# Retention by a Gram matrix: scores from the untransformed context, values computed two stages earlier

## What was changed

Scores are (x Wh)(c Wh)^T = x (Wh Wh^T) c^T. The new kernel computes the Gram matrix of each head's weights once, in the cross attention, and holds it in SBUF (pg.gram). A head then makes qT from the Gram matrix and xnT, and takes the scores against cT, the context as loaded, without a kT. The values are matmuls of cT with Wh, which give token rows directly, without transposes: those of heads 2 and 3 are computed in the cross attention, stored to DRAM (vals) and loaded with their head, and those of heads 0 and 1 are computed in the layernorm, into SBUF. In the cross attention 6 MB of the 8 MB of clearing stores are issued behind the stores of the values. The layernorm loads the context of heads 0 and 1 ahead of its third batch, and uses the space of wg in place of a buffer of its own. The loops over heads are unrolled on TensorE, VectorE and GpSimd.

```diff
@@ -20,6 +20,7 @@
...
+HV = 2
@@ -75,6 +76,8 @@
...
+        self.gram = self.sb(ctx, "gram", [P, NH * HD])
+        self.wh = self.sb(ctx, "wh", [P, HV, HD])
@@ -124,6 +127,9 @@
...
+        wh, whT = sb("wh", [P, NH - HV, HD]), sb("whT", [P, NH, HD])
+        cT = [sb(f"cT{i}", [P, T]) for i in range(NH - HV)]
+        v_out = mask[:, 0:2, :]
@@ -164,6 +170,13 @@
...
+        VALUES = (NH - HV) * TB
@@ -180,12 +193,27 @@
                 for b in range(B):
                     sp.dma_start(c[:, TB * b:TB * b + TB, :],
                                  pg.dram["context"][b].rearrange("(n p) d -> p n d", p=P)).then_inc(c_in[b], 16)
+                sp.dma_start(pg.wh[:], pg.dram["wh"][:, 0:HV, :]).then_inc(wh_in, 16)
+                sp.dma_start(wh[:], pg.dram["wh"][:, HV:NH, :]).then_inc(wh_in, 16)
+                sp.dma_start(whT[:], pg.dram["whT"]).then_inc(wh_in, 16)
+                for i in range(NH - HV):
+                    sp.dma_start(cT[i][:], pg.dram["contextT"][HV + i]).then_inc(cT_in[i], 16)
                 for layer in range(2):
                     sp.dma_start(pg.dram[f"list{layer}"], pg.dram[f"unused{layer}"]).then_inc(listed, 16)
                 sp.wait_ge(zeroed, 1)
-                for e in range(2):
-                    for n in range(NT):
-                        sp.dma_start(pg.dram[f"total0_{e}"][n * P:(n + 1) * P, :], zeros[:]).then_inc(listed, 16)
+
+                def clear(tiles):
+                    for e in range(2):
+                        for n in tiles:
+                            sp.dma_start(pg.dram[f"total0_{e}"][n * P:(n + 1) * P, :], zeros[:]).then_inc(listed, 16)
+
+                clear(range(TB))
+                for g in range(VALUES):
+                    sp.wait_ge(value_copied, g + 1)
+                    sp.dma_start(pg.dram["vals"][g // TB, :, g % TB, :], v_out[:, g % 2, :]).then_inc(value_stored[g % 2], 16)
+                clear(range(TB, NT))
+                for i in range(2):
+                    sp.wait_ge(value_stored[i], 8 * VALUES)
                 sp.wait_ge(listed, 32 + 32 * NT)
             @block.gpsimd
@@ -233,10 +261,23 @@
                     nc.scalar.activation(tb[:, i % 3, :], src, ACT.Copy, scale=s)
                     nc.scalar.activation(t[:, i % 3, :], src, ACT.Copy, scale=s).then_inc(scaled, 1)
+                def copy_values(g):
+                    act.wait_ge(valued, g + 1)
+                    if g < 2:
+                        act.wait_ge(masked, NT)
+                    else:
+                        act.wait_ge(value_stored[g % 2], 16 * (g // 2))
+                    nc.scalar.copy(v_out[:, g % 2, :], bank[4 + g % TB][:]).then_inc(value_copied, 1)
+
+                act.wait_ge(gram_ready, 1)
+                nc.scalar.copy(pg.gram[:], bank[4][:]).then_inc(gram_copied, 1)
                 act.wait_ge(scale_ready, 1)
                 for b in range(B):
                     four = slice(TB * b, TB * b + TB)
                     multiply_scale(2 * b, c[:, four, :].rearrange("p n d -> p (n d)"), scale[:, 1:2])
+                    if b:
+                        for g in range(2 * b - 2, 2 * b if b < B - 1 else VALUES):
+                            copy_values(g)
                     multiply_scale(2 * b + 1, xh[:, four, :].rearrange("p n d -> p (n d)"), scale[:, 0:1])
                     if b:
                         copies(b - 1)
@@ -345,21 +386,41 @@
                                                 start=(k == 0), stop=(k == KC - 1))
                     last.then_inc(product, 1)
+                def values(i):
+                    pe.wait_ge(cT_in[i], 16)
+                    for t in range(TB):
+                        g = i * TB + t
+                        if g >= TB:
+                            pe.wait_ge(value_copied, g - TB + 1)
+                        for b in range(B):
+                            last = nc.tensor.matmul(bank[4 + t][:, b * HD:(b + 1) * HD],
+                                                    cT[i][:, b * S + t * P:b * S + (t + 1) * P], wh[:, i, :],
+                                                    start=True, stop=True)
+                        last.then_inc(valued, 1)
+
+                pe.wait_ge(wh_in, 48)
+                for h in range(NH):
+                    last = nc.tensor.matmul(bank[4][:, h * HD:(h + 1) * HD], whT[:, h, :], whT[:, h, :], start=True,
+                                            stop=True)
+                last.then_inc(gram_ready, 1)
+                pe.wait_ge(gram_copied, 1)
+                values(0)
                 for n in range(NT):
                     if n % TB == 0 and n:
                         multiply(n - 1)
+                        if n == (B - 2) * TB:
+                            values(1)
                     turn(n)
                     if n % TB:
                         multiply(n - 1)
                 multiply(NT - 1)
-def layernorm(pg, name, routed, spare, preload):
+def layernorm(pg, name, routed, first, spare, heads):
     nc, x, bank = pg.nc, pg.x, pg.bank
     with ExitStack() as ctx:
         xh = pg.sb(ctx, name + "_normed", [P, 4, D])
-        y = pg.sb(ctx, name + "_routed", [P, 2, TB, D])
@@ -376,6 +437,9 @@
...
+        VALUES = HV * TB
+        woven = [range(3 * b, min(3 * b + 3, VALUES)) for b in range(B)]
         with nc.Block() as block:
             @block.gpsimd
@@ -383,7 +447,7 @@
                 for n in range(NT):
                     b = n // TB
                     pool.wait_ge(fetched[b][0], 16)
-                    nc.gpsimd.tensor_tensor(x[:, n, :], x[:, n, :], y[:, b % 2, n % TB, :], ALU.add
+                    nc.gpsimd.tensor_tensor(x[:, n, :], x[:, n, :], first[b % 2][:, n % TB, :], ALU.add
                                             ).then_inc(first_summed, 1)
             @block.vector
@@ -431,6 +495,9 @@
                 for b in range(B):
                     normalise(b)
                     copies(b)
+                    for g in woven[b]:
+                        act.wait_ge(valued, g + 1)
+                        nc.scalar.copy(heads.vals[g // TB][:, g % TB, :], bank[4 + g % TB][:]).then_inc(heads.value_ready, 1)
             @block.tensor
             def _(pe):
@@ -442,16 +509,31 @@
                         last = nc.tensor.transpose(bank[n % 4][:, k * P:(k + 1) * P], xh[:, n % 4, k * P:(k + 1) * P],
                                                    pg.ident)
                     last.then_inc(turned, 1)
+                    for g in woven[n // TB] if n % TB == TB - 1 else ():
+                        h, t = g // TB, g % TB
+                        if t == 0:
+                            pe.wait_ge(heads.cT_in[h], 16)
+                        if g >= TB:
+                            pe.wait_ge(heads.value_ready, g - TB + 1)
+                        for b in range(B):
+                            last = nc.tensor.matmul(bank[4 + t][:, b * HD:(b + 1) * HD],
+                                                    heads.cT[h][:, b * S + t * P:b * S + (t + 1) * P], pg.wh[:, h, :],
+                                                    start=True, stop=True)
+                        last.then_inc(valued, 1)
             @block.sync
             def _(sp):
                 for b in range(B):
                     if b >= 2:
                         sp.wait_ge(summed, TB * (b - 1))
-                    for e, to in enumerate((y[:, b % 2], spare[:, TB * b:TB * b + TB, :])):
+                    if b == 2:
+                        for h in range(HV):
+                            heads.load_context(sp, h)
+                    for e, to in enumerate((first[b % 2], spare[:, TB * b:TB * b + TB, :])):
                         sp.dma_start(to, routed[e][b * S:(b + 1) * S, :].rearrange("(n p) d -> p n d", p=P)
                                      ).then_inc(fetched[b][e], 16)
-                preload(sp)
+                for h in range(HV):
+                    heads.load_decay(sp, h)
 class Shared:
@@ -1784,20 +1866,22 @@
         self.w = pg.sb(ctx, "rt_w", [P, KC // 2, D])
         self.halves = [(name, parts, slice(k, k + KC // 2)) for name, parts in (("wg", self.wg), ("wo", self.wo))
                        for k in (0, KC // 2)]
-        self.wh = [pg.sb(ctx, f"rt_wh{i}", [P, HD]) for i in range(2)]
+        self.vals = [pg.sb(ctx, f"rt_vals{i}", [P, TB, B * HD]) for i in range(2)]
         self.cT = [pg.sb(ctx, f"rt_cT{i}", [P, T]) for i in range(2)]
         self.decay = [pg.sb(ctx, f"rt_decay{i}", [P, TB, S]) for i in range(2)]
-        self.head_in = [pg.sem(f"rt_head_in{i}") for i in range(2)]
-
-    def load(self, sp, h, i):
-        dram = self.pg.dram
-        sp.dma_start(self.wh[i][:], dram["wh"][h]).then_inc(self.head_in[i], 16)
-        sp.dma_start(self.cT[i][:], dram["contextT"][h]).then_inc(self.head_in[i], 16)
-        sp.dma_start(self.decay[i][:], dram["decay"][h]).then_inc(self.head_in[i], 16)
-
-    def preload(self, sp):
-        self.load(sp, 0, 0)
-        self.load(sp, 1, 1)
```

(105 more changed lines are left out.)

## What the kernel has to compute

```python
def _L1_xattn_ref(x, k, v, Wh, wg_w, wo_w, gn_gamma, gn_beta):   # k = v = ctx_2048
    Q = jnp.einsum('bshd,hde->bshe', xh, Wh)
    K = jnp.einsum('bshd,hde->bshe', kh, Wh)
    V = jnp.einsum('bshd,hde->bshe', vh, Wh)
    scores = jnp.einsum('bshe,bthe->bhst', Q, K) / jnp.sqrt(jnp.float32(hd))
    Dn = _decay_masks(h, s)
    masked = scores * Dn[None, :, :, :]
    A = jnp.maximum(jnp.abs(masked.sum(axis=0)), 1.0)
    O = jnp.einsum('hst,bthe->bshe', A, V).reshape(b, s, dim)
    ...
x = x + _L0_xattn_ref(_layernorm(x, axis=-1), ctx_2048, mask_Bx1xS2_ff0)
x = x + _L0_ffn_ref(_layernorm(x, axis=-1), ...)
x = x + _L1_xattn_ref(_layernorm(x, axis=-1), ctx_2048, ctx_2048, ...)
x = x + _L1_ffn_ref(_layernorm(x, axis=-1), ...)
```

## Baseline

| | |
|---|---|
| time, median of 3 runs | 1654.49 us (1652.21 to 1656.41) |
| the profiled execution's own time | 1649.46 us |
| span of the profiled execution | 1647.7 us |
| mean granted TensorE clock | 0.935 |
| busy: PE, PEld | 1346.8 us (82%), 808.7 us (49%) |
| busy: DVE, ACT, POOL | 513.0, 404.3, 649.0 us |
| DMA | 273.29 MB, mean 166 GB/s |

### Its profile

How to read it: one execution, slowest core, us unless ns; L and a number is a source line. 1 busy time by engine, 2 the same in 40 slices (tenths; PEclk the granted TensorE clock), 3 DMA queues, 4 the chain that set the end, 5 groups by cost and what they waited for, 6 DMA issues and landing times. The chain is left out here.

```text
span 1647.7 us, 18950 instructions
## 1 busy us (share of the span) xinstructions
PE 1346.8 (82%) x5735; PEld 808.7 (49%) x5735; DVE 513.0 (31%) x1356; ACT 404.3 (25%) x688; POOL 649.0 (39%) x611
## 2 busy tenths in 40 slices
PE   0147999599999999990699899789659999999996
PEld 0026776254554545540455577556325555555553
DVE  7875773011111111114410466465401111111110
ACT  3632321011111111111534111223013333233331
POOL 4320577333333333324330334036514555445443
PEclk9977999799999999995899899789869999999998
DMA  9106410299999999964430000652175555555543
GB/s 377 69 1 260 153 61 1 74 337 381 362 380 367 370 385 362 387 205 161 167 144 0 13 1 1 275 154 76 39 192 94 92 101 95 92 97 92 98 77 45
DMA packets 91021, 273.29 MB, mean 166 GB/s; under 512 B 26780, under 2 KB 29596, under 8 KB 77360
## 3 DMA queue, kind: packets, MB, share of 16 engines
q1 hardware_dynamic: 60448, 217.90, 35.2%
q0 software_dynamic: 30496, 54.43, 17.7%
HBM read 223.91 MB, written 52.64 MB: 168 GB/s over the span
## 5 line engine op out<-in xcount | busy, mean ns | idle before, releaser
L1682 PE MATMUL bank<-e_gate_up,x_res 128*128 x632 | 221.3, 494 | 0.8 <-ACT x_res L1728 0.8
L1643 POOL DMA_INDIRECT out<-x_res,e_entries x79 | 124.4, 1574 | 215.3 <-ACT x_res L1740 146.1
L1411 POOL DMA_INDIRECT total<-e_y,e_targets x64 | 91.8, 1435 | 193.8 <-ACT e_y L1507 184.0
L1702 PE MATMUL bank<-e_down,x_res 96*128 x316 | 152.5, 606 | 14.5 <-DMA e_down<-in_down 13.9
L1456 PE MATMUL bank<-e_gate_up,e_xT 128*64 128x352 f32 x1024 | 159.4, 464 | 0.7 <-ACT e_xT L1498 0.7
L499 PE MATMUL bank<-r_xnT,s_gate_up 128*128 128x256 f32 (+2 forms) x640 | 150.8, 395 | 7.3 <-DVE x_res L531 7.3
L1682 PEld LDWEIGHTS bank<-e_gate_up,x_res 128*128 128x128 f32 x632 | 116.0, 194 | 65.9 <-issue 4.7
L499 PEld LDWEIGHTS bank<-r_xnT,s_gate_up 128*128 128x128 f32 (+2 forms) x640 | 114.9, 183 | 39.1 <-issue 12.0
L508 PE MATMUL bank<-s_down,s_hT 128*128 128x512 f32 (+2 forms) x256 | 122.1, 618 | 10.2 <-DVE s_hT L526 10.2
L624 POOL DMA_INDIRECT list<-r_entries,r_slots x96 | 94.9, 988 | 87.9 <-DVE r_entries L847 59.8
L1456 PEld LDWEIGHTS bank<-e_gate_up,e_xT 128*64 128x64 f32 x1024 | 79.8, 138 | 82.8 <-issue 56.9
(11 more groups left out here) (274 smaller groups left out, 1853.5 us busy)
## 6 DMA issues: line engine op xcount, KB each, us to landing
e_gate_up<-in_gate_up SPq DMA_DIRECT2D x64, 1408.0 KB, 9.3
e_down<-in_down SPq DMA_DIRECT2D x32, 1024.0 KB, 12.5
e_down_rest<-in_down_rest SPq DMA_DIRECT2D x32, 384.0 KB, 14.0
e_gate_up<-in_gate_up SPq DMA_DIRECT2D x16, 768.0 KB, 16.3
total<-xa_zeros SPq DMA_DIRECT2D x32, 256.0 KB, 8.8
rows<-r_normed SPq DMA_DIRECT2D x32, 256.0 KB, 3.0
e_down<-in_down SPq DMA_DIRECT2D x16, 384.0 KB, 14.0
x_res<-in_x SPq DMA_DIRECT2D x4, 1024.0 KB, 9.0
```

The lines of the kernel that those rows point to most:

```text
L1411: nc.gpsimd.indirect_dma_start(out=dram[f"total0_{e}"], out_offset=bass.IndirectOffsetOnAxis(ap=targets[i][:, e:e + 1], axis=0), in_=y[i][ ...
L1643: nc.gpsimd.indirect_dma_start(out=total, out_offset=bass.IndirectOffsetOnAxis(ap=entries[:, j, 0:1], axis=0), in_=y[j % 2], in_offset=Non ...
L1682: last = nc.tensor.matmul(bank[j % 2][:, 0:2 * W], xT[j % 2][:, k, :], gate_up[:, bass.ds(e * (KC * 2 * W) + k * 2 * W, 2 * W)], start=(k ...
L1702: last = nc.tensor.matmul(bank[6 + j % 2][:], hT[0:w, c, :], down[:, bass.ds(e * (NP * D) + c * D, D)], start=(c == 0), stop=(c == NP - 1))
```

## Expected

TensorE was taken to set the pace inside the retention heads. 21.3 us saved there, less 4.5 us in the layernorm and 5.5 us in the cross attention, left 11.3 us saved: 1643 us, range 1633 to 1652 us.

## Timing with the edit

Change in run time: -1.2%.

| | before | after |
|---|---|---|
| time, median | 1655.45 us (1652.21 to 1657.54, 4 runs) | 1635.16 us (1632.29 to 1642.20, 4 runs) |
| ratio | | 0.9884, 95% interval 0.9858 to 0.9910 |
| time of the profiled execution | 1649.46 us | 1642.20 us |
| its span | 1647.7 us | 1640.3 us |

A forecast was written before the change was run, and what follows sets the result against it.

The forecast's parts named there:

- 21.3 us saved in the heads: Retention heads: one projection and the transposes leave TensorE's path, 5.3 us a head and 21.3 us for four.
- 4.5 us lost in the layernorm: Layernorm: value copies delay the square roots VectorE waits for; three batches overrun, hardly at full clock; 4.5 us taken.
- 5.5 us in the cross attention: End of the cross attention: late value copies, then clearing stores landing after 124 us, lengthen the stage by 5.5 us.
- a head loses one projection and the transposes: Each retention head: a 3.44 us projection and 1.91 us of transposes go, 5.3 us; the 0.97 us wait stays.
- ScalarE's value copies in front of the square root: Layernorm: 3.7 us for three groups and their last copy before the root; at half clock batches overrun 2 to 2.5 us.
- the late values: Cross attention: the second four value groups start about 101.5 us; the last copy, also waiting for stores, ends at 108 us.
- VectorE by 4.5 us: Cross attention: ACT scales the last normed block, near 4 us, only after 108 us; VectorE wanted it at 107.5 us.
- the clearing stores issued last: Cross attention: 24 clearing stores behind the values take 0.65 us each to issue, 15.6 us from 108 us.
- a group of four value matmuls: Early values in cross attention and layernorm: a group is 8 records, 0.86 us at full clock, 1.7 us at half.

The follow-up runs named there:

- the second profile: The changed kernel profiled again without an edit, against the kernel before: 1645.26 us against 1659.79 us, ratio 0.9898.

## Review

### Why the forecast came out right, and where terms were off

The forecast was 1643 us, faster, from 21.3 us saved in the heads, 4.5 us lost in the layernorm and 5.5 us in the cross attention: 11.3 us in all. The kernel took 1635 us against 1655 us (ratio 0.9884, 0.9858 to 0.9910), so the saving was 20 us, nearly twice the forecast one. The saving in the heads was sized rightly (four heads of 5.46 us less make 21.8 us); the two losses were taken too large, that of the cross attention above all.

**Main cause: TensorE work taken out of the four heads, where TensorE hardly waits (0.97 us a head before, 0.72 us after).** The forecast said that a head loses one projection and the transposes, 5.3 us. A head went from 29.64 to 24.18 us, 5.46 us, and four of them give 21.8 us; the stage went from 120.3 and 122.0 us in two profiles to 100.5 and 100.0 us. The other three stages that the change touches together lost 3.1 and 5.1 us against the first profile of the kernel before. Touched stages in all: from 409.6 and 411.7 us to 392.9 and 394.3 us, 17 us on average, a ratio of 0.990 on 1655 us, within the measured interval.

**Neither half of the change gives this alone.** With the Gram matrix alone, values computed inside the head, a head took 27.74 us and the kernel a ratio of 0.9962; with the early values alone, both projections kept, a head took 27.60 us and the ratio was 0.9981. Each saves about 2 us a head, since either way the transposes go and 3.4 to 3.7 us of another product must stay. Only when the scores need no kT and the head needs no values does the projection of the context go too: 1.9 and 2.0 us alone, 5.5 us together. The forecast counted the pair rightly but did not say that the parts do not add.

**The layernorm: size near, cause half named.** The forecast had ScalarE's value copies in front of the square root for 4.5 us, 2 to 2.5 us in each of three batches at the lower clock; the stage grew by 2.8 to 3.4 us. The wait was there: in the first profile VectorE waited 2.55, 0.27 and 1.24 us for the roots of the second, third and fourth batch, 0.27 us each before. But with the root moved ahead of the copies the stage was still 52.2 us against 50.5 us. With no value work at all, only two contexts loaded ahead of the third batch, it was 51.8 us. Those loads make the third batch land late; GpSimd's adds then run beside VectorE's chain of 4-column operations, up to 1.19 us each instead of 0.17. This was not in the forecast. The kernel before has the same effect in another place: one of these operations, a scalar operation that computes the variance, took 1.19 us for the second batch, beside GpSimd's adds, and 0.17 us for the third, just after they had ended. The Trainium skill, page "SBUF — State Buffer", section "SBUF: two separate sides", says that a VectorE operation in a two-port mode, or with two SBUF inputs where the GpSimd operation reads SBUF, and a GpSimd operation exclude each other for a whole instruction. The trace agrees as far as the reciprocal, with one input, kept its 0.18 us beside the same GpSimd adds while products of two inputs took 1.18 us, about as long as one of the adds (4.92 us for four). The scalar operation of 1.19 us has one input and would have to be in such a mode, which no row tells.

**The cross attention: the term that was mis-sized, 5.5 us against 0.3 us and 2.3 us in two profiles.** The forecast let the late values hold ScalarE until 108 us, VectorE by 4.5 us and, with the clearing stores issued last, the end by 5.5 us. The waits came nearly so: the last value copy ended at 107.06 us, and VectorE's last quantising began at 110.94 instead of 107.50 us, 3.4 us late. What the forecast left out is that the late work met less in its way. Its first operation took 0.69 us instead of 2.37 us, since GpSimd's 3.05 us subtract had ended by then. And the eight matmuls that follow VectorE's next adds to x took 1.89 us in the first profile and 3.57 us in the kernel before; in the second profile they took 3.45 us, and the stage 127.26 us instead of 125.29 us. So in the first profile none of the 3.4 us was left at VectorE's last add, which ended at 124.55 us (124.67 us before); the 0.3 us came from the clearing stores, which ended their issue at 121.7 us, 0.59 us each, and for which SyncE waited 3.1 us more. In the second profile VectorE's last quantising began at 111.79 us, 4.3 us late, and 2.3 us of that reached the end. That the first profile lost almost nothing is in part luck: the one whose eight matmuls met the lower clock lost 2 us more. A small slip went the other way: the forecast priced a group of four value matmuls at 0.86 us at the full clock, while 16 of the 128-column records that it went by took 1.91 us, 0.95 us for a group's eight, and four groups took 3.79 us here.

**What stays open.** The four untouched stages took 1238.1 and 1243.6 us in two profiles of the kernel before and 1247.4 to 1256.2 us in five of the changed kernels. If the change cost them the 9 us between those means, a touched gain of 17 us would leave a ratio of 0.995, outside both intervals measured for the changed kernel (0.9858 to 0.9910, and 0.9855 to 0.9942), and the kernel with the Gram matrix alone would be no faster, where it measured 0.9940 to 0.9984. The first profile of the kernel before was of an execution quicker than all its timed runs, and the two of the changed kernel were of its slowest ones. Besides, all but one of the five were taken in a series in which the kernel before took 1659.8 us instead of 1655.5 us. A cost of a few microseconds there is not excluded.

### What to carry to other kernels

Where one engine runs without a gap, count its instructions by stage, and ask which product can be moved to a stage where that engine is idle; price the guest stage by its waits alone, since 20 us of TensorE work (11.3 us in the cross attention, 8.5 us in the layernorm) lengthened the two stages by only 3.7 and 5.1 us in two profiles. An algebraic change and a change of place can need each other: cost every combination, not each by itself. A delay handed to another engine is not yet a delay of the stage: look at what ran beside the delayed work, which may be quicker when it comes later, and place long GpSimd work away from chains of tiny VectorE operations.

### What the runs showed of the hardware

The first eight 512-column matmuls of the heads took 3.70 us in one profile of the kernel before and 5.41 us in the other, at a granted clock of 1.00 and 0.68, with the same program. The Trainium skill, page "TensorE: Matmul & The Clock Gate", section "What's actually happening", calls the number of slow matmuls run-variable, since the gate's phase is not tied to the kernel; these two rows agree. In the five profiles of changed kernels the first eight took 3.70 us once and 5.44 to 6.00 us four times. In stages of this size that alone is worth about 2 us, more than several of the effects looked for here. A stage under heavy DMA load (share 0.91), where nothing was changed, took 448.5 to 454.9 us in seven profiles.
